# Splitting the embedding tables from the raw pieces instead of from a scaled copy

### What is the reference?

```python
T, D = 512, 256                       # per core
x = x + attention(layernorm(x))       # decayed linear attention, 256 wide
h = layernorm(x)
q = h @ Wq.T                          # product keys: 4 heads, 2 halves
sx, ix = top_k(sim[0], 8); sy, iy = top_k(sim[1], 8)
scores, indices = best 8 of the 64 sums sx + sy, per head   # experts 0..4095
w = silu(einsum(h, down_embed[indices])) * softmax(scores)
experts = einsum(w, up_embed[indices])
mlp = (silu(h @ Wg.T) * (h @ Wu.T)) @ Wd.T
x = x + mlp + experts
```

### What does the change do?

The scaled copy goes away. ScalarE writes the high half straight from the raw piece, with the scale in the same instruction, to a place of its own: for pieces 6, 7, 0, 1, 8 and 9 one of four places in the buffers that held scaled copies, for the others the second half of piece m - 2's bytes, which are free once that piece's low half is written. GpSimd then multiplies the raw piece by the scale in place, and subtracts the high half in a second instruction; the low half goes to the first half of the piece's own bytes. So ScalarE has one pass for each piece instead of two (down) or one (up, as before), VectorE none instead of one (up), GpSimd two instead of one. VectorE only signals that the up scale is there. The scratch output of the first six sums of squares is now one buffer.

```diff
+        def piece(s, m):
+
+            if s == 1:
+                return parts[:, m, 0]
+            if m in HOME_OF:
+                return homes[:, HOME_OF.index(m) % 4]
+            return parts[:, m - 2, 1]
...
-        VECTOR_SCALED = 8
+        HOME_OF = (6, 7, 0, 1, None, None, NDOWN, NDOWN + 1)
         scaled_sb = sbuf("scaled", NSCALED * PIECE)
+        homes = scaled_sb[:, PIECE:].bitcast(F16).rearrange("p (n c) -> p n c", n=4)
...
             def emb_hi(m):
 
-                if m < VECTOR_SCALED:
-                    act.wait_ge(sem("dn_scales"), 1 if m < 2 else 2)
-                    if m >= NSCALED:
-                        act.wait_ge(sem("emb_lo"), m - NSCALED + 1)
-                    copy(scaled[:, m % NSCALED], raw_emb[:, m * PIECE:(m + 1) * PIECE], col(ws + (DN0 if m < 2 else DN))).then_inc(sem("dn_scaled"), 1)
-                    act.wait_ge(sem("dn_scaled"), m + 1)
-                else:
-                    act.wait_ge(sem("scaled"), m - VECTOR_SCALED + 1)
-                copy(parts[:, m, 0], scaled[:, m % NSCALED]).then_inc(sem("emb_hi"), 1)
+                act.wait_ge(sem("dn_scales"), 1 if m < 2 else 2)
+                if m >= NDOWN:
+                    act.wait_ge(sem("upw_scales"), 1)
+                if m >= 2 and m not in HOME_OF:
+                    act.wait_ge(sem("emb_lo"), m - 1)
+                if m in (NDOWN, NDOWN + 1):
+                    act.wait_ge(sem("z_full"), 2 * BLOCKS)
+                copy(piece(0, m), raw_emb[:, m * PIECE:(m + 1) * PIECE], emb_scale(m)).then_inc(sem("emb_hi"), 1)
...
-            def emb_scaled(m):
-
-                dve.wait_ge(sem("emb_lo"), m - NSCALED + 1)
-                dve.tensor_scalar(scaled[:, m % NSCALED], raw_emb[:, m * PIECE:(m + 1) * PIECE], col(ws + UP), None,
-                                  ALU.mult).then_inc(sem("scaled"), 1)
...
-            emb_scaled(NDOWN)
+            dve.sem_inc(sem("upw_scales"), 1)
             product(0)
-            emb_scaled(NDOWN + 1)
             product(1)
-            emb_scaled(NDOWN + 2)
             g_lo(0)
             product(2)
-            emb_scaled(NDOWN + 3)
             product(3)
             g_lo(1)
-            emb_scaled(NDOWN + 4)
             build(3)
             g_lo(2)
             g_lo(3)
             product(4)
-            emb_scaled(NDOWN + 5)
             product(5)
-            emb_scaled(NDOWN + 6)
             build(4)
-            emb_scaled(NDOWN + 7)
             g_lo(4)
...
             def emb_lo(m):
                 pool.wait_ge(sem("emb_hi"), m + 1)
-                pool.tensor_tensor(parts[:, m, 1], scaled[:, m % NSCALED], parts[:, m, 0], ALU.subtract).then_inc(sem("emb_lo"), 1)
+                raw = raw_emb[:, m * PIECE:(m + 1) * PIECE]
+                pool.tensor_scalar(raw, raw, emb_scale(m), None, ALU.mult).then_inc(sem("emb_scaled"), 1)
+                pool.wait_ge(sem("emb_scaled"), m + 1)
+                pool.tensor_tensor(piece(1, m), raw, piece(0, m), ALU.subtract).then_inc(sem("emb_lo"), 1)
```

More of the change, by code:

```diff
@@ L79, in dense_kernel @@
         parts = embs[:, :].bitcast(F16).rearrange("p (m s c) -> p m s c", m=NPIECE, s=2)
+        def piece(s, m):
[4 more added lines that the diff above has]
+            return parts[:, m - 2, 1]
         def down_w(s, k, i):
             at = k * BLOCKS * P + (i % BLOCKS) * P
-            return parts[:, i // BLOCKS, s, at:at + P]
+            return piece(s, i // BLOCKS)[:, at:at + P]
         def up_w(s, i):
             at = (i % BLOCKS) * D
-            return parts[:, NDOWN + i // BLOCKS, s, at:at + D]
+            return piece(s, NDOWN + i // BLOCKS)[:, at:at + D]
         a = Region(embs, NDOWN * PIECE)
@@ L150, in dense_kernel @@
         NSCALED = 3
-        VECTOR_SCALED = 8
+        HOME_OF = (6, 7, 0, 1, None, None, NDOWN, NDOWN + 1)
         scaled_sb = sbuf("scaled", NSCALED * PIECE)
+        homes = scaled_sb[:, PIECE:].bitcast(F16).rearrange("p (n c) -> p n c", n=4)
         scaled = scaled_sb[:, :].rearrange("p (n c) -> p n c", c=PIECE)
-        squared = [scaled[:, n].bitcast(BF16) for n in (0, 1, 0, 2, 2, 2)]
+        squared = [scaled[:, n].bitcast(BF16) for n in (0, 0, 0, 0, 0, 0)]
         squared += [late[:, P_LATE + n * PIECE:P_LATE + (n + 1) * PIECE].bitcast(BF16) for n in (0, 1, 0)]
@@ L219, in dense_kernel, with emb_scale @@
         UNUSED = 80
+        def emb_scale(m):
+            return col(ws + (DN0 if m < 2 else DN if m < NDOWN else UP))
         def weight_parts(m):
@@ L593, in squares @@
             def squares(n, src, into):
-                if n >= 2:
+                if n >= 1:
                     act.wait_ge(sem("squares"), n)
```

### Where does the old version spend its time?

The page is one execution under the profiler, slowest core; times in us unless marked ns, Lnnn a source line. Parts: engine busy times, 40 slices in busy tenths (PEclk is TensorE's granted clock), DMA queues, the critical chain, the costliest instruction groups (busy, mean ns, idle before and its releaser), DMA issues.

```text
span 227.8 us, 3313 instructions; the slowest of 8 cores (222.0 to 227.8 us)
## 1 busy us (share of the span) xinstructions
PE 183.9 (81%) x1202; PEld 120.8 (53%) x1202; DVE 183.8 (81%) x399; ACT 131.5 (58%) x175; POOL 77.2 (34%) x41
## 2 busy tenths in 40 slices
PE   7399957969997899499986699349698694979992
PEld 2368942433432366177532365134487483969882
DVE  1637777199999999899999999999999999999000
ACT  2594477279378999776992986082643434255000
POOL 0230000009735675822352746053408230304300
PEclk9769996799999999979999799958799799799999
DMA  4999993019900010000000000000000000000000
GB/s 132 222 304 338 319 334 95 0 62 298 374 9 0 20 50 25 0 1 0 3 0 0 0 0 3 0 1 0 3 0 0 4 0 23 3 0 26 23 0 26
DMA packets 5648, 15.36 MB, mean 67 GB/s; under 512 B 1088, under 2 KB 3904, under 8 KB 4224
## 3 DMA queue, kind: packets, MB, share of 16 engines
q1 hardware_dynamic: 5360, 14.89, 21.1%
q10 hardware_dynamic: 272, 0.26, 0.3%
HBM read 14.10 MB, written 0.52 MB: 64 GB/s over the span
## 4 chain that ended last, share of the span: by engine, by line
DVE 49%; PE 9%; issue 7%; ACT 2%; POOL 2%; DVEq 0%; ACTq 0%
PE psum L524 8%; DVE small L1054 7%; DVE late L1086 6%; DVE one_hot L1057 5%; DVE small L1046 5%; DVE one_hot L1059 4%; DVE scaled L1100 4%; DVE embs L282 4%; DVE scaled L1086 2%; DVE small L960 2%; POOL one_hot L1242 2%; DVE one_hot L989 1%; DVE small L803 1%; DVE small L970 1%; DVE zone L978 1%
## 5 line engine op out<-in xcount | busy, mean ns | idle before, releaser
L524 PE MATMUL psum<-embs 128*128 128x256 f16 x384 | 47.1, 287 | 5.4 <-POOL embs L282 2.9
L1233 POOL TENSOR_TENSOR embs<-scaled,embs 128x1024 f16<-128x1024 f32 x16 | 36.1, 2259 | 41.1 <-ACT embs L560 41.0
L332 PE MATMUL psum<-small,embs 128*128 128x512 f16 x192 | 46.6, 394 | 2.3 <-ACT zone L677 2.3
L524 PEld LDWEIGHTS psum<-embs 128*128 128x128 f16 x384 | 39.2, 103 | 12.1 <-issue 3.0
L560 ACT ACTIVATE embs<-scaled 128x1024 f16<-128x1024 f32 x22 | 23.3, 1057 | 22.5 <-DVE scaled L1100 16.1
L332 PEld LDWEIGHTS psum<-small,embs 128*128 128x128 f16 x192 | 18.9, 102 | 24.5 <-ACT zone L677 4.2
L510 PE MATMUL psum<-one_hot 128*128 128x128 f16 x256 | 18.8, 233 | 15.5 <-ACT small L560 6.9
L510 PEld LDWEIGHTS psum<-one_hot 128*128 128x128 f16 x256 | 17.4, 118 | 18.9 <-issue 17.7
L332 PE MATMUL psum<-small,late 128*128 128x512 f16 x96 | 21.6, 379 | 2.6 <-DVE zone L978 2.0
L677 ACT ACTIVATE zone<-psum,small 128x512 f32<-128x512 f32 x32 | 20.9, 680 | 4.5 <-PE psum L332 4.5
L418 PE MATMUL psum<-one_hot,small 128*128 128x512 f16 x48 | 14.2, 453 | 5.0 <-DVE small L771 3.0
(11 more groups left out here) (149 smaller groups left out, 308.8 us busy)
## 6 DMA issues: line engine op xcount, KB each, us to landing
embs<-in_down SPq DMA_DIRECT2D x4, 1024.0 KB, 21.4
embs<-in_up SPq DMA_DIRECT2D x4, 1024.0 KB, 11.1
zone<-in_wg SPq DMA_DIRECT2D x1, 1024.0 KB, 10.8
zone<-in_wu SPq DMA_DIRECT2D x1, 1024.0 KB, 12.8
zone<-in_wd SPq DMA_DIRECT2D x1, 1024.0 KB, 14.5
zone<-in_wq SPq DMA_DIRECT2D x1, 512.0 KB, 10.5
late<-small SPq DMA_DIRECT2D x16, 32.0 KB, 1.9
out<-late SPq DMA_DIRECT2D x4, 128.0 KB, 1.7
```

Of the source, the lines that this page charges most:

```text
L332: last = pe.matmul(dst, stat(s, k), mov(m, k), start=(n == 0), stop=(n == 3 * ks - 1))
L524: last = pe.matmul(bank(UP_BANK[c % 2])[:, 0:D], g_s[:, c % 2, m, i, :], up_w(w, i), start=(i == 0 and (m, w) == HALVES[0]), stop=(i == NI ...
L1233: pool.tensor_tensor(parts[:, m, 1], scaled[:, m % NSCALED], parts[:, m, 0], ALU.subtract).then_inc(sem("emb_lo"), 1)
```

### How long did it take before?

| | us |
|---|---|
| time, median of 3 runs (lowest, highest) | 228.01 (227.56, 229.31) |
| the profiled execution's own time | 229.6 |
| its span on the slowest core, core 4 (others 222.0 to 226.4) | 227.8 |
| busy: TensorE matmul, VectorE, ScalarE, GpSimd | 183.9, 183.8, 131.5, 77.2 |
| VectorE busy in 85 to 105, 105 to 125, 125 to 145, 145 to 168 us | 18.66, 19.58, 19.34, 22.55 |
| ScalarE busy in the same | 16.60, 14.28, 13.82, 11.39 |
| GpSimd busy in the same | 10.62, 6.40, 11.23, 7.37 |
| chain that ended last, share of the span | VectorE 49%, TensorE 9%, issue 7%, ScalarE 2%, GpSimd 2% |

### What was predicted before the run?

The prediction took VectorE to bound the kernel from 85 to about 200 us: 228.0 - 6.0 (scalings removed) + 11 (added holds) = 233, less 2 for unheld PSUM products and earlier ScalarE hand-over, 231.0 us, range 223.5 to 236.5.

### Did it help?

Run time went up by 4.6%.

The changed kernel took 238.92 us (median of four runs) beside 228.32 us for the kernel before: ratio 1.0455, 95% interval 1.0383 to 1.0528, so about 4.6% slower. An execution can fall in a slower state of the chip; every ratio here compares fast runs alone (for the changed kernel 237.52 to 239.20 us), while its median of four takes in one slow run of 247.59 us.

The account below looks back on a forecast made before the run.

Parts of the forecast that it names:

- VectorE bounds the kernel from 85 to 200 us: From 85 to about 200 us VectorE, busy 93 to 98%, carries the waits; its gains and losses move the end about one for one.
- a VectorE operation is held until GpSimd ends: Beside a GpSimd subtraction of 2.14 us, VectorE loses up to about 1.9 us; products read from PSUM run on undisturbed.
- the scaling on GpSimd takes 1.1 to 2.1 us: GpSimd's added scaling of each of 16 pieces, estimated at half to all of the subtraction's time, 1.1 to 2.1 us.
- the added holds sum to 11 us: Of fourteen pieces after 84 us, 11 GpSimd scalings meet a held VectorE operation, for about 1.0 us each: 11 us.
- taking VectorE's scalings away removes no hold: VectorE's long scalings, up to 2.65 us, include GpSimd's hold, which would fall on whichever operation comes instead.
- 6.0 us come off VectorE: Eight scalings removed from VectorE at 0.75 us each, taking 6.0 us off the time.
- ScalarE's earlier hand-over: ScalarE no longer waits for VectorE's scalings; together with holds falling on PSUM products, 2 us off.
- The strongest way to the other side: GpSimd's scaling holds VectorE little or falls in gaps, giving 223 us; faster by over 1% had chance 0.25.

### Why was the prediction wrong, though it had the direction?

**The main cause.** The change put a second instruction of 2.84 us on GpSimd for each of the 16 pieces. With that instruction alone left out, the kernel took 224.47 us instead of 238.92; with it alone added to the kernel before, 242.45 us. It costs time in two ways. VectorE stands still inside its own instructions while GpSimd works on a piece: its busy time between 85 us and its first product of 128 x 1024 elements (at 178.85 us in the changed kernel) is 13.5 us longer than with that instruction left out. And at the end of the up pieces VectorE waits 2.1 us for GpSimd's last subtraction; without that wait the kernel took 235.37 us, and the part up to there was 2.0 us shorter. The new places of the high halves cost nothing that was measured: with all of them kept and the second pass moved to ScalarE, the kernel took 223.17 us, 2.3% less than before the change.

**That VectorE bounds the kernel from 85 to 200 us, so that its gains and losses move the end one for one: right for losses, not for gains.** The part from 85 us to that product grew by 10.2 us and the span by 9.0. But behind the up scale (the scale of the up table, ready at 131.5 us in the changed kernel) the chain runs on GpSimd, as the prediction did not foresee, and VectorE's share of the whole chain fell from 49% to 33%. Even with GpSimd's scaling left out, VectorE was busy 7.7 us less behind the up scale and that part only 4.3 us shorter.

**That a VectorE operation is held until GpSimd ends, with products read from PSUM left out of it: right, and reductions are free of it too.** A multiplication of two operands in SBUF took 3.39 us instead of 1.22, one on a single element per partition 2.08 us instead of 0.15. Reductions (1.22 us) and products read from PSUM (0.75 us) were not held. The Trainium skill, SBUF — State Buffer, section "Who interferes with whom", says that a VectorE instruction with two SBUF inputs contends with a GpSimd instruction that reads SBUF, and that one in a 2-port mode and a GpSimd instruction exclude each other for the whole instruction ("the other fully blocks"), and names reductions as free of it on this chip; this case's traces agree, by the 3.39 and 2.08 us beside GpSimd and the unchanged 1.22 us of the reduction.

**That the scaling on GpSimd takes 1.1 to 2.1 us: wrong, 2.84 us.** It was put below the subtraction because it reads one operand instead of two. The trace has it a third longer. The Trainium skill, GPSIMD Engine Reference, section "4.1 Engine selection", calls one-input work on GpSimd "roughly line-rate" and only two-input work about twice slower; here the one-input form was the slower, 2.84 us against 2.12 us for as many elements, and the measurement decides. The subtraction writes float16 and the scaling float32, but that is not the whole of it: a product of two float32 inputs with a float32 output took 2.35 us.

**That the added holds sum to 11 us, and that taking VectorE's scalings away removes no hold: right in total, by two errors that cancel.** Against the kernel before, VectorE's busy time rose by 7.6 us ahead of the up scale, and by 3.5 us behind it once the 6.0 us of scalings are taken out: 11.1 us. But against the changed kernel with GpSimd's scaling left out it rose by 13.5 us, so that instruction was put too low by 2.5 us; and 2.4 us of holds went with what was removed, where the prediction had none. Ahead of the up scale the pieces had been subtracted partly beside searches and reductions, which are not held, and doubling GpSimd's time there (17.3 to 36.4 us busy) drove it into operations that are. Behind it the scalings that went had borne 4.6 us of holds of their own (10.6 us busy, 6.0 us of work), and part of these went with them.

**That 6.0 us come off VectorE, and that ScalarE's earlier hand-over is worth another 2 us: this is the step that failed.** The 6.0 us were right as work, not as time, and the sum had no term for waiting. Behind the up scale VectorE's idle time rose from 1.1 to 7.1 us, by as much as the scalings had been worth: 3.8 us for TensorE's scatter (the one-hot matmuls that spread the routing weights) and 2.1 us for GpSimd's last low half, with small waits besides. Of this, the wait for TensorE is there even with no GpSimd scaling at all (3.1 us; 4.5 us idle in all): with everything of the change but that instruction the kernel gained 4.4 us (224.47 against 228.86), where the prediction had 8. And no earlier hand-over by ScalarE shows where VectorE waited. The scatter that its fourth product needs ended 7.3 us behind the up scale in the changed kernel (at 138.94 us) and 7.4 us behind it in the kernel before (at 132.05), where VectorE, with its scalings in between, came to that product only 3.2 us later. The scatter and the product, first in the kernel before, then in the changed one:

```profile
130.67 1.38 PE L510 MATMUL psum<-one_hot 128*128 128x128 f16 x16
135.23 0.74 DVE L1086 SCALAR_TENSOR_TENSOR late<-psum,small,zone 128x512 f32<-128x512 f32 x1
```

```profile
137.57 1.37 PE L522 MATMUL psum<-one_hot 128*128 128x128 f16 x16
138.98 0.75 DVE L1097 SCALAR_TENSOR_TENSOR late<-psum,small,zone 128x512 f32<-128x512 f32 x1 [2.97 <-PE psum L522]
```

TensorE was no later than before; VectorE had nothing left to fill the time with. Whether the scatter could have come sooner is open: ScalarE stood 7.4 us ahead of its first up piece, until the up scale was there, with z blocks (Silu of the products with the down table) behind it in its program, and no run took that stand away.

Put together with what was measured: 228.3 - 6.0 + 11.1 + 6.0 (new idle time behind the up scale) - 0.9 (less idle ahead of it) = 238.5 us. The prediction had 231.0 us, the same sum with -2 in the place of +5.1. Of the 5.1 us, 3.5 are there with GpSimd's scaling left out, and 1.6 come with it. That 238.5 falls so near the 238.92 us measured is in part luck: on the traces the same terms give 227.8 + 0.2 + 10.2 - 1.4 = 236.8 us, since what lies ahead of 85 us took 0.2 us more and what lies behind the up pieces 1.4 us less.

**The strongest way to the other side**, scaling that falls in gaps and leaves 223 us, did not come. With the second pass on ScalarE the time was 223.17 us, but the agreement in number is luck: there too the part that runs from 85 us (82.2 us in that run) to the first product of 128 x 1024 was shorter by 3.6 us and not by 6.0, and the rest of the difference came ahead of it.

### What carries over to other kernels?

Work moved from VectorE to GpSimd need not be off VectorE: here 16 GpSimd instructions of 2.84 us, 14 of them behind 85 us, added 13.5 us to VectorE's busy time. A single one can hold VectorE for nearly its own length (a subtraction of 2.14 us made an operation of 0.15 us take 2.08) where two-operand SBUF work or scalings are due, so look which operations stand beside it, since reductions and reads from PSUM ran on. Here the second pass belonged on ScalarE, which had idle time in the same stage: with the same 16 passes on GpSimd the kernel took 238.92 us, on ScalarE 223.17 us. And when an engine at 97% loses work, read first how far the next engine is behind it: here only 4.3 of 6.0 us could be had.

### What had not been expected of the hardware

A scaling of 128 x 1024 float32 in place, with the scale in SBUF, took 2.84 us on GpSimd, and a subtraction of as many elements with two inputs and a float16 output 2.12 us; on ScalarE the scaling took 1.15 us, on VectorE 0.75 us. GpSimd is held in its turn: beside VectorE its scaling took up to 4.33 us, and the 16 of them 51.3 us instead of the 45.4 us that 16 times 2.84 makes.
